# Edge products beside mask products, plane by plane, in a graph attention kernel

### What does this kernel compute?

```python
h = jnp.maximum(_layernorm(x), 0.0)
# attention, W: (4, 128, 32)
h = jnp.einsum('ni,hid->hnd', h, W)
energy = leaky_relu(s_src[:, :, None] + s_dst[:, None, :], 0.2)
energy = jnp.where(adj[None] > 0, energy, NEG_INF)
h_prime = jnp.einsum('hij,hjd->hid', softmax(energy, axis=-1), h)
x = x + reshape(h_prime, (N, 128))
# second layer: two rounds of relu(h @ w_self.T + (adj @ h) @ w_neigh.T)
```

### Which lines change?

Each plane of a step takes its two edge products directly ahead of its eight mask products. The wait for the step's masks stands ahead of both. `edges_done` is signalled by the last edge product of the chunk's last step. The number of products, their operands and their places in PSUM stay.

```diff
                     for s in range(CHUNK * c, CHUNK * c + CHUNK):
-                        for k in range(PLANES):
-                            mm = edges_of(s, k)
-                    mm.then_inc(edges_done, 1)
-                    for s in range(CHUNK * c, CHUNK * c + CHUNK):
                         pe.wait_ge(masks_ready, i * TURN + (s + 1))
                         pe.sem_inc(waited, 1)
                         for k in PLANE_ORDER:
+                            mm = edges_of(s, k)
+                            if s % CHUNK == CHUNK - 1 and k == PLANE_ORDER[-1]:
+                                mm.then_inc(edges_done, 1)
                             mm = heads_of(s, k)
                             mm.then_inc(masks_free if k == PLANE_ORDER[-1] else plane_done, 1)
```

### What did one profiled run look like?

How to read it: one execution, slowest core, us unless ns; L and a number is a source line. 1 busy time by engine, 2 the same in 40 slices (tenths; PEclk the granted TensorE clock), 3 DMA queues, 4 the chain that set the end, 5 groups by cost and what they waited for, 6 DMA issues and landing times. The chain is left out here.

```text
span 2683.3 us, 114554 instructions
## 1 busy us (share of the span) xinstructions
PE 2577.1 (96%) x49987; PEld 2065.9 (77%) x49987; DVE 2071.5 (77%) x7417; ACT 1565.6 (58%) x1712; POOL 179.1 (7%) x301
## 2 busy tenths in 40 slices
PE   7599999999999999999999999599999999999999
PEld 7599999999999999999999999354444445444444
DVE  4888899899999999999999999665555555555554
ACT  6688889989999999999999998231000000000000
POOL 2121011011001110111011000000000000000000
PEclk9799999999999999999999999799999999999999
DMA  7898566676576566666576111200000000000000
GB/s 117 223 146 105 91 113 96 93 121 95 93 120 104 86 121 102 95 115 104 84 127 101 52 48 56 91 1 1 0 0 0 0 0 1 12 20 32 0 31 16
DMA packets 83985, 188.85 MB, mean 70 GB/s; under 512 B 9120, under 2 KB 26528, under 8 KB 83872
## 3 DMA queue, kind: packets, MB, share of 16 engines
q0 software_dynamic: 41472, 67.13, 26.5%
q1 hardware_dynamic: 42400, 120.41, 13.8%
HBM read 371.66 MB, written 17.17 MB: 145 GB/s over the span
## 5 line engine op out<-in xcount | busy, mean ns | idle before, releaser
L638 ACT ACTIVATE MK<-SN,TB 128x1024 fp8e5<-128x1024 f32 x1328 | 1388.5, 1139 | 8.9 <-PEq L183 8.9
L566 PE MATMUL acc<-XR,MK 128*128 128x66 f16 x32768 | 1040.9, 194 | 13.5 <-issue 8.4
L566 PEld LDWEIGHTS acc<-XR,MK 128*128 128x128 fp8e5 x32768 | 1028.8, 98 | 15.2 <-issue 15.0
L883 PE MATMUL sum<-ED,HS 128*128 128x512 fp8e5 x4096 | 890.3, 379 | 0.1
L1047 DVE TENSOR_SCALAR ED<-PK 128x128 uint16 (+1 forms) x4096 | 462.3, 187 | 413.5 <-PE sum L883 413.4
L883 PEld LDWEIGHTS sum<-ED,HS 128*128 128x128 f16 x4096 | 400.8, 98 | 478.4 <-issue 3.7
L705 DVE TENSOR_TENSOR MK<-MK,AU 128x2048 uint16<-128x2048 uint16 x512 | 623.8, 1218 | 75.5 <-ACT MK L638 72.0
L690 DVE TENSOR_SCALAR MK<-SN,NT 128x1024 fp8e5<-128x1024 f32 x720 | 519.8, 746 | 0.0
L566 PE MATMUL acc<-XR,AU 128*128 128x99 f16 x8192 | 404.0, 212 | 5.7 <-issue 1.9
L566 PEld LDWEIGHTS acc<-XR,AU 128*128 128x128 fp8e5 x8192 | 388.0, 99 | 11.1 <-issue 9.8
L1031 ACT ACTIVATE OT<-sum,SC 128x512 f32<-128x512 f32 x16 | 9.7, 690 | 360.8 <-PE sum L883 360.8
(11 more groups left out here) (127 smaller groups left out, 684.3 us busy)
## 6 DMA issues: line engine op xcount, KB each, us to landing
XR<-xs SPq DMA_DIRECT2D x128, 528.0 KB, 3.8
CA<-in_adj POOLq DMA_DIRECT2D x224, 256.0 KB, 10.3
SN<-srow SPq DMA_DIRECT2D x8, 2048.0 KB, 15.2
xs<-X SPq DMA_DIRECT2D x8, 1056.0 KB, 9.9
CB<-in_adj POOLq DMA_DIRECT2D x56, 128.0 KB, 7.9
PK<-in_x SPq DMA_DIRECT2D x8, 512.0 KB, 6.1
XG<-in_x SPq DMA_DIRECT2D x8, 512.0 KB, 6.2
x<-XG SPq DMA_DIRECT2D x8, 512.0 KB, 6.5
```

The costliest lines, as they stand in the source:

```text
L566: return pe.matmul(acc[:, bank, col:col + rhs.free_size()], lhs, rhs, start=False, stop=False, skip_group_check=True)
L638: c = act.activation(MK[:, n % MASKS, h, :], SN[:, g % 2, h, :], ACT.Relu, bias=TB[:, n, h:h + 1], scale=BIG, saturate=False)
L883: mm = pe.matmul(acc[m][:], HS[:, n, part, :], edges, start=(opens and n == 0 and part == 0), stop=(n == NB - 1 and part == 1), skip_group ...
```

### How fast was the old version?

| | |
|---|---|
| median of 3 runs | 2688.05 us (2680.72 to 2688.54) |
| the profiled execution's own time | 2685.09 us |
| its span in the trace | 2683.3 us |
| TensorE (PE) busy | 2577.1 us, 96% of the span |
| VectorE (DVE) busy | 2071.5 us, 77% |
| ScalarE (ACT) busy | 1565.6 us, 58% |
| mask products (L566, 66 columns) | x32768 |
| edge products (L566, 99 columns) | x8192 |
| edge products start | 109.6 to 1674.0 us |

### What was predicted before the run?

TensorE was taken to set the attention's pace, unchanged at 10.87 us a chunk. At most 4 us gained at group changes against about 1 us lost gave a 1 to 2 us gain: 2686 us, range 2673 to 2701.

### Did it help?

Change in run time: +0.94%.

The changed kernel took 2711.4 us (median of 6 runs, 2703.68 to 2716.36) against 2687.02 us of the kernel before in the same series: a ratio of 1.0094, with a 95% interval of 1.0077 to 1.0111. It is slower by about 24 us, outside the predicted range of 2673 to 2701 us. The profiled execution has a span of 2712.0 us, where the kernel before had 2683.3.

What follows compares the result with a forecast made beforehand.

Steps and rivals of the forecast that it cites:

- The same products, so the same 10.87 us a chunk: Attention, TensorE: 64 edge products (2.93 us) plus 256 mask products (7.94 us) stay 10.87 us; shape switching taken as zero.
- The masks are early enough: A chunk's first mask is wanted 2.93 us earlier; the mask examined would still be 3.6 us early, so no steady-turn wait.
- The edge buffer's later release does not bind in the steady turns: Buffer comes free at the chunk's end instead of 2.93 us into it; VectorE's unpacking still has 3.8 us to spare.
- Up to 4 us gained at the group changes: At seven group changes, early planes' sum copies start up to 0.6 us sooner against the step's end; at most 4 us.
- About 1 us lost where TensorE runs dry: Where TensorE already runs dry, within the 10.3 us of waiting before its products, about 1 us is lost.
- The way to slower that was named, late masks after each group change: VectorE copies sums first, masks come late: eight stalls up to 2.93 us, about 2711 us; slower by over 0.3%: 0.18.

### Why was the prediction wrong?

The forecast was 2686 us and no measurable change; the kernel took 2711.4 us, slower by 0.9%.

The main cause is the place of one wait, which nearly always was already satisfied. The new order puts the wait for a step's masks at the head of every turn of the loop, right behind the jump, where TensorE has nothing queued. In a steady turn the mask was done 4.0 us earlier, but the two sequencer instructions of the wait (work out the value, wait and count) take 0.20 us, and at that place nothing covers them. A turn went from 24.06 to 24.30 us, some 11 us in 49 turns (seven in each of the first seven groups; in the last the masks set part of the pace). The cause is shown from both sides: with the old order kept and that one wait moved ahead of the edges the kernel took 2713.41 us, against 2683.79 us of the kernel before; with the new order kept and 16 edge products put ahead of the wait it took 2683.88 us, against 2684.81 us of the kernel before.

A second loss hangs on the same wait. At a group change TensorE stood idle 0.50 instead of 0.21 us between clearing the sums and the first products, and after five of the seven changes the granted clock was 0.76 in the next 7 us (1.2 GHz for part of them), against one of seven before: 1.5 us each, about 6 us more. The kernel with the old order and the moved wait had it after four of seven, so the lower clock does not need the new order. Two kernels had it after none: the new order with 16 edge products ahead of the wait, and the new order in the second chunk of each turn alone. With two edge products ahead of the wait the idle time came in two pieces, and it was four of seven. What decides at a single change is not shown, and the length of the pause alone does not: in the kernel with the old order and the moved wait one pause of 2.43 us, from the start of the last product to that of the next, was not followed by the lower clock, and with two products ahead four pauses of 2.0 to 2.1 us were. The time of the pauses moved too (group changes 194.5 us apart before and 197.8 after), and no run takes length and time apart. The Trainium skill, TensorE: Matmul & The Clock Gate, section on what is actually happening, says that the lower clock is the default and that activity releases it. The trace fits this in part: in the five stretches 1.2 GHz began 0.3 to 0.9 us behind the first product after the pause, and two pauses of 2.3 us were not followed by it.

A third loss is a wait that was real. At the start of the attention the first masks are not ready, and without the 64 edge products ahead of them TensorE's first product came 4.8 us later.

Step by step:

- "The same products, so the same 10.87 us a chunk": the products did keep their pace. A plane takes 0.34 us, which is 2.74 us a step and 10.9 us a chunk, so switching between the shapes 32 times a chunk costs nothing measurable, as forecast. The step failed in what it left out: it added up products alone, and put the price of passing a wait at nothing without a reason. The gap at the head of a turn was no term of the sum; it measured 0.46 us in a steady turn, where the kernel before has 0.25.
- "The masks are early enough": right in the steady turns, and it was the wrong question. It asked whether the wait would block, not what passing it costs where nothing is queued.
- "The edge buffer's later release does not bind in the steady turns": VectorE waited for it 7 times, 12.4 us in total, and it did not set the time. The old order with an early release lost just as much, and the kernel with 16 products ahead still waited 6.2 us for the buffer and lost nothing.
- "Up to 4 us gained at the group changes": TensorE's wait for the copies of the sums fell only from 9.9 to 9.3 us, and the pause as a whole grew, from about 2.14 to 2.30 us at each change.
- "About 1 us lost where TensorE runs dry": too small. The attention's first group took 7.9 us more, 227.79 against 219.85 from its clear to the next: 4.8 us because its first product came 6.1 us after the clear instead of 1.3, held by masks, and about 1.7 at the heads of its turns; the last 1.4 were not separated.
- The way to slower that was named, late masks after each group change, has almost the measured time, 2711 us, by coincidence; it is not what happened. At the seven changes the first mask was done about 6 us ahead of the first product. TensorE waited 9.0 us for masks over 8 waits in all, one of them 5.8 us at the start.

### What carries over to other kernels?

A satisfied wait need not be free: price its instructions where the engine has nothing queued, above all behind a loop's jump, and keep enough products ahead of it (16 of 46 ns hid 0.20 us, two did not). When a change moves a wait, test it with the wait and the order apart, since here the order that looked like the change was worth nothing either way. Idle time that the profile puts down to "issue", once per turn of a loop, was here time of TensorE's sequencer, and is worth looking up in its records.

### What was not expected of the hardware?

A wait with a value worked out from the loop's counter took 0.20 us from its first instruction to the product behind it, about as long as four edge products. And with a pause of 2 to 2.4 us between the products of two groups the granted clock fell to 1.2 GHz after some changes and not after others: five of seven in the changed kernel, one of seven in the kernel before, none of seven in the two kernels that kept 16 or more edge products ahead of the first wait and had pauses of about 2.0 us. Which pauses are followed by it stays open.
